# Loads ordered by readiness, row stores moved to ScalarE's queue, and one pair of score chunks moved ahead of the transposes

**Trace summary.** How to read it: one execution, slowest core, us unless ns; L and a number is a source line. 1 busy time by engine, 2 the same in 40 slices (tenths; PEclk the granted TensorE clock), 3 DMA queues, 4 the chain that set the end, 5 groups by cost and what they waited for, 6 DMA issues and landing times. The chain is left out here.

```text
span 2832.3 us, 65636 instructions
## 1 busy us (share of the span) xinstructions
PE 2786.7 (98%) x27008; PEld 1306.1 (46%) x27008; DVE 2610.8 (92%) x2728; ACT 2423.4 (86%) x4467; POOL 530.5 (19%) x559
## 2 busy tenths in 40 slices
PE   9898999999999999999999999999999999999998
PEld 7663444444444444444444444444444444445665
DVE  3478999999999999999999999999999999993886
ACT  4347999999999999999999999999999999996444
POOL 2101111111111111111111111111111111103553
PEclk9999999999999999999999999999999999999999
DMA  6655333333333333333323333333333333324551
GB/s 201 210 170 146 94 101 101 99 93 93 95 96 97 99 97 97 101 101 99 93 91 94 97 98 100 95 99 101 101 98 94 94 93 96 94 61 148 146 149 45
DMA packets 216877, 302.81 MB, mean 107 GB/s; under 512 B 33216, under 2 KB 158656, under 8 KB 210144
## 3 DMA queue, kind: packets, MB, share of 16 engines
q1 hardware_dynamic: 216576, 298.61, 34.5%
HBM read 196.29 MB, written 102.76 MB: 106 GB/s over the span
## 5 line engine op out<-in xcount | busy, mean ns | idle before, releaser
L711 DVE TENSOR_REDUCE b_chunk_max<-pair 128x1 f32<-128x1024 f32 x2048 | 2363.4, 1217 | 22.4 <-PE pair L576 13.7
L673 ACT ACTIVATE b_probs<-pair 128x512 f32<-128x512 f32 x4096 | 2217.1, 595 | 155.6 <-PE pair L593 39.1
L606 PE MATMUL pair<-b_probs,b_v 128*32 128x256 f32 x16384 | 1309.6, 391 | 5.1
L593 PE MATMUL pair<-b_q,b_k 54*128 54x512 f32 x4096 | 1258.6, 538 | 0.2 <-ACT b_probs L673 0.2
L576 PE MATMUL pair<-b_k,b_q 54*128 54x512 bf16 x4096 | 797.5, 387 | 19.3 <-DVE b_chunk_max L711 11.0
L593 PEld LDWEIGHTS pair<-b_q,b_k 54*128 54x128 f32 x4096 | 666.3, 190 | 26.7 <-issue 9.9
L576 PEld LDWEIGHTS pair<-b_k,b_q 54*128 54x128 bf16 x4096 | 195.7, 92 | 855.0 <-issue 826.0
L606 PEld LDWEIGHTS pair<-b_probs,b_v 128*32 128x32 f32 x16384 | 324.4, 108 | 518.5 <-issue 274.6
L768 POOL TENSOR_TENSOR b_v<-b_v_room,b_zeros 128x256 f32<-128x256 f32 x64 | 47.0, 734 | 1844.6 <-DMA b_v_room<-v_rows 1758.9
L1179 ACT ACTIVATE b_probs<-pair,c_b_col 128x512 f32<-128x512 f32 x128 | 77.6, 689 | 58.7 <-PE pair L1120 58.5
L753 POOL TENSOR_TENSOR b_coarse<-b_row,b_zeros 128x512 bf16<-128x512 f32 x64 | 81.8, 1279 | 80.0 <-DMA b_row<-rows 42.1
(11 more groups left out here) (65 smaller groups left out, 1004.9 us busy)
## 6 DMA issues: line engine op xcount, KB each, us to landing
fine_parts<-b_fine SPq DMA_DIRECT2D x64, 512.0 KB, 12.4
b_k<-fine_parts SPq DMA_DIRECT2D x128, 256.0 KB
rows<-a_full SPq DMA_DIRECT2D x64, 256.0 KB
b_row<-rows SPq DMA_DIRECT2D x64, 256.0 KB, 11.5
coarse_parts<-b_coarse SPq DMA_DIRECT2D x64, 256.0 KB, 8.3
b_q<-coarse_parts SPq DMA_DIRECT2D x128, 128.0 KB
b_k<-coarse_parts SPq DMA_DIRECT2D x128, 128.0 KB
b_q<-fine_parts SPq DMA_DIRECT2D x128, 128.0 KB
```

The source lines that it names most:

```text
L593: nc.tensor.matmul(banks[bank_of[head, b]], exact(k2[par][a:a + R2, t * P:(t + 1) * P]), exact(q2[par][a:a + R2, j // 2 * N:(j // 2 + 1) * ...
L606: last = nc.tensor.matmul(banks[out_bank[head]][32 * j:32 * j + VW, half * VH:(half + 1) * VH], v2[head % 2][:, t * VW:(t + 1) * VW], prob ...
L673: nc.scalar.activation(probs[:, t % PR, j * N:(j + 1) * N], banks[bank_of[head, b]], ACT.Exp).then_inc(block_read, 1)
L711: nc.vector.tensor_reduce(chunk_max[head % 2][:, c:c + 1], scores1[c % 2][:, :], AX.X, ALU.max).then_inc(chunk_read, 1)
```

**Starting point.**

| what | value |
| --- | --- |
| median of three runs | 2832.88 us |
| the profiled execution's own time | 2834.05 us |
| its span, first to last instruction | 2832.3 us |
| TensorE matmuls busy | 2786.7 us (98%) |
| VectorE busy | 2610.8 us (92%) |
| ScalarE busy | 2423.4 us (86%) |
| GpSimd busy | 530.5 us (19%) |
| mean granted TensorE clock | 0.995 |
| issue of a row store at L147 on SyncE, min/median/max | 565/893/8655 ns, 64 issues |
| first and last issue of a row store | at 12.4 and 205.9 us |
| TensorE busy from 266.8 to 275.4 us | 0.00 of 8.60 us |
| TensorE busy from 275.4 to 290.0 us | 14.60 of 14.60 us, granted clock 0.78 |
| TensorE busy from 200 to 220 us | 18.80 of 20.00 us |

**Computes.**

```python
Q, K, V = x @ Wq + bq, x @ Wk + bk, x @ Wv + bv            # split into 16 heads of 16
scores = einsum('bqhd,bkhd->bhqk', Q, K) * 16 ** -0.5
scores = scores + slopes[:, None, None] * (k_pos - q_pos)   # ALiBi
a = einsum('bhqk,bkhd->bqhd', softmax(scores), V).reshape(B, S, D) @ Wo + bo
x = layernorm(x + a)
f = gelu(x @ U1 @ V1 + b1) @ U2 @ V2 + b2                   # tanh form, rank 64, width 1024
return layernorm(x + f)
```

**Change tried.** Row stores leave SyncE's list and are issued by ScalarE after it has copied the next block's transposes. SyncE's list is reordered. The pair of chunks that came behind the transposes now comes before them on TensorE, and before `make_low` on VectorE.

```diff
-        def store_rows(sp, g):
+        def store_rows(act, g):
             b, j = divmod(g, NB)
+            act.wait_ge(full_ready, (g + 1) * QK)
             for i, (n, c) in enumerate(HALVES):
-
-                sp.wait_ge(full_ready, g * QK + i + 1)
-                sp.dma_start(rows[...], full[i][:, j * N:(j + 1) * N]).then_inc(rows_stored[j], 16)
+                act.dma_start(rows[...], full[i][:, j * N:(j + 1) * N]).then_inc(rows_stored[j], 16)
...
                 def block_ahead(g):
                     first_phase["load_block"](sp, g + NB)
-                    first_phase["store_rows"](sp, g)
                 for j in range(NB):
                     block_ahead(j)
                 load_rows(0)
                 load_rows(1)
-                first_phase["store_values"](sp, 0)
                 block_ahead(4)
                 sp.wait_ge(ones_set, 10)
-                block_ahead(5)
                 store_parts(0)
                 load_rows(2)
+                block_ahead(5)
+                first_phase["store_values"](sp, 0)
+                load_pass1(0)
                 block_ahead(6)
                 store_parts(1)
-                load_pass1(0)
+                load_rows(3)
                 block_ahead(7)
+                load_pass1(1)
                 first_phase["store_values"](sp, 1)
-                load_pass1(1)
+                block_ahead(8)
                 store_parts(2)
-                load_rows(3)
-                block_ahead(8)
...
                 first_phase["store_values"](sp, 2)
-                for g in range(3 * NB, 3 * NB + 2):
-                    first_phase["store_rows"](sp, g)
                 load_max(0)
-                for g in range(3 * NB + 2, NG):
-                    first_phase["store_rows"](sp, g)
                 load_pass1(2)
...
@@ tensor
+                    chunk_pair(g, QK - 1)
                     if g + 1 < NG:
                         first_phase["transpose_x"](pe, g + 1)
-                    chunk_pair(g, QK - 1)
@@ scalar
                     first_phase["add_bias"](act, g)
                     if g + 1 < NG:
                         first_phase["copy_turned"](act, g + 1)
+                    first_phase["store_rows"](act, g)
```

More of the change, by code:

```diff
@@ L140, in load_inputs @@
             load_block(sp, 3)
-        def store_rows(sp, g):
+        def store_rows(act, g):
             b, j = divmod(g, NB)
+            act.wait_ge(full_ready, (g + 1) * QK)
             for i, (n, c) in enumerate(HALVES):
-                sp.wait_ge(full_ready, g * QK + i + 1)
-                sp.dma_start(rows[b * H + c * HH:b * H + (c + 1) * HH, n, :, j * N:(j + 1) * N],
+                act.dma_start(rows[b * H + c * HH:b * H + (c + 1) * HH, n, :, j * N:(j + 1) * N],
                              full[i][:, j * N:(j + 1) * N]).then_inc(rows_stored[j], 16)
```

**Estimate beforehand.** TensorE was taken to set the pace in the first phase; 7.3 (wait) + 3.5 (clock) + 1 (chunk pair and list) - 1 (ScalarE's issues) = 10.8 us gained, for 2822 us, range 2813 to 2830 us.

**After the run.** Change in run time: +0.77%.

The change made the kernel slower: 2854.8 us median of four runs (2852.07 to 2858.6) against 2832.65 us of the kernel before (four runs, 2831.96 to 2833.45). The ratio is 1.0077, with a 95% interval of 1.0064 to 1.0089, or about 22 us.

A forecast was written before the change was run, and what follows sets the result against it.

The forecast's parts named there:

- ScalarE's new issues ... fit into its waits for projections: Projections: four issues a block at 0.9 us fit into ScalarE's 29.3 us of waits between 78 and 125 us.
- The 1 us charged for the last block's issues: End of projections: only the last block's ScalarE issues stand ahead of the first exponentials, charged as 1 us of loss.
- TensorE's wait for the loads of its first pass 1 chunk: Projections: the 7.3 us wait for head 0's loads vanishes, as they are issued at least 10 us earlier.
- The low clock around the stop: Two stretches around the first chunk's wait, granted clock 0.93 and 0.81: 5.2 us of clock, 3.5 us counted as gain.
- The earlier pair: Projections: the earlier chunk pair and a less jammed list recover part of TensorE's idle time, 1 us together.
- Attention keeps TensorE busy, so the gain reaches the end: Attention behind the projections: TensorE stays busy there, so the 10.8 us gained before reach the kernel's end.
- The later 8.6 us stop in the attention: At 266.8 us: stays, because its loads follow constants and maxima released by attention's own progress.
- The way to a slower kernel: Projections: ScalarE's issues held up to 8.655 us, PSUM ring fills, TensorE stops twice more: about 2840 us; slower 0.05.
- The predicted sum: Whole kernel: 7.3 us wait, 3.5 clock, 1 pair and list, less 1 for ScalarE's issues, 10.8 us gained.

**Why the prediction was wrong.**

The prediction was 2822 us, 11 us faster; the kernel took 2854.8 us, 22 us slower.

**The main cause.** The row stores, moved to ScalarE, use a second DMA queue on the same DMA engines. There they go out as soon as they are made, in the middle of the urgent transfers, all of which are on SyncE's queue, and take data rate from them. With the changed order of SyncE's list but the row stores left in it, the kernel took 2833.92 us (ratio 0.9998, 0.9988 to 1.0007); with the old order and the row stores on ScalarE, 2850.44 us (1.0056). The chunk pair's new place alone took 2836.09 against 2834.81 us. With the row stores of three batches cut to an eighth of their bytes, the number of issues and the lists unchanged, the changed kernel took 2820.44 us, level with the 2822.18 us of the kernel before under the same cut.

From 75 to 80 us, with value store and loads in the same order, SyncE's queue moved 1.80 MB where the row stores stood in its list, and 1.05 MB beside ScalarE's 0.54 MB; from 60 us to the first exponential the row stores are about the same share of the bytes before (11.5 of 27.57 MB) and after (11.98 of 30.69 MB). In the changed kernel the 2 MB value stores land in 26.5 us (median) instead of 13.3, x comes late by up to 10.0 us a block, and TensorE waits 25.9 us for transfers between 60 and 222 us instead of 7.3, with the granted clock down to 0.74 in the worst 20 us. The first exponential comes 19.7 us later, and the end 20.0 us. No run kept ScalarE's queue and held the stores back until the urgent loads had landed, so what the second queue costs apart from the earlier moment is not shown.

The Trainium skill, page "DMA: Bandwidth & Descriptors", section "Queues, rings and completion order", says that each DMA engine goes round-robin, packet by packet, between the queues that have work for it, and its section "Issuing engines are not separate DMA queues" that transfers issued by several engines run on the same 16 DMA engines and interleave. The trace agrees in what it shows: SyncE's and ScalarE's queues both move data from 71 to 85 us, and their sum, 266 GB/s, is near the 255 GB/s of SyncE's queue alone when the stores are in its list. The turn-taking itself no run here shows.

**The step that failed** was "ScalarE's new issues ... fit into its waits for projections", four issues a block of 0.9 us each. It priced the moved stores by the time that ScalarE spends on issuing them, and that time is nearly hidden: the matmuls' waits for ScalarE sum to 0.2 us in the first 340 us, although ScalarE's additions of the bias at least twice wait behind its own issues, 9.3 us in all. The 1 us charged for the last block's issues was not paid either: they end at 220.62 us, while ScalarE still waits for the first scores. What had to be priced were the 256 KB of each store, which no longer stand in line behind the urgent loads; the sum had put them at nothing. The profile before had the warning: the DMA share was 0.65 and 0.74 around the stop, and 0.82 from 60 to 80 us.

**TensorE's wait for the loads of its first pass 1 chunk was to vanish,** all 7.3 us of it, because head 0's loads would start earlier. The half about the start held: head 0's parts landed at 71.42 us, 10.8 us earlier (predicted: some 8), and their loads started at 71.30 us (predicted: near 75). The half about duration failed: the twelve loads took 22.4 us to issue instead of 6.3 us, behind a 2 MB value store and beside ScalarE's row stores, and 6.2 of the 7.3 us remained. With the row stores left on SyncE the same order took 12.9 us for them and the stop did vanish.

**Clock and chunk pair.** The low clock around the stop was counted as 3.5 us to be won. The low clock became more instead: over the five 20 us stretches between 80 and 200 us whose clock is below 1.00 (0.90, 0.85, 0.91, 0.74, 0.83) the shortfall sums to 15.4 us, against 5.2 us before, part of it inside the stops. The earlier pair by itself moved nothing that can be measured (1.0004, 0.9994 to 1.0013), where 1 us had been counted for it and a freer list.

**"Attention keeps TensorE busy, so the gain reaches the end"** held with the other sign, since the loss reached the end. The later 8.6 us stop in the attention stayed, as predicted, at 9.8 us: TensorE is busy 0.48 of the 9.00 us from 286 us.

**The way to a slower kernel** was named as ScalarE held in its issues until the PSUM ring fills, for 2840 us. The time fell on that side, but by another way: TensorE waited for data, not for ScalarE.

**Even without the second queue there was no gain that can be measured.** With the new order and the stores on SyncE, the stop at the first chunk was gone, but the first exponential came only 2.7 us earlier (199.1 against 201.8 us), and the time was that of before within its interval, which leaves room for some 3 us. TensorE waited 3.5 us for the first maxima, which were made at 172.6 us but stored at 188.84 us, behind row stores in the same list. The profile before shows that limit: the maxima are made at 179.41 us and their store goes out at 191.14 us, behind eight row stores whose issues take 18.43 us. Their store moved by 2.3 us, and the first exponential by about as much. The predicted sum, 7.3 us of stop and the rest upon it, assumed that nothing else stood close behind the stop that it removed. Cutting the row bytes in the kernel before was worth 12.3 us (2834.49 to 2822.18), so that the 2822 us of the prediction is about the time of this kernel with most row stores out of the way, not with them on another queue; that the two numbers meet is chance.

**What to carry to other kernels.**

An in-order list of transfers is also a priority list: moving bulk stores that nobody needs soon to another engine's queue frees the list but gives those stores a share of the data rate at once. Before moving a transfer, look at the DMA share of the stretch and price its bytes against what is urgent there, not only the issue time; where the engines are busy (here 0.65 to 0.82), bulk is better behind the urgent loads in the same list, which here kept the time as it was and did not improve it. After removing one stop, look for the next transfer that is just in time, here the maxima: it caps what the removed stop can give back.

**What the runs showed of the hardware.**

- A second queue did not raise the total: 266 GB/s for two queues and 255 GB/s for one over the same 14 us, 189 and 194 GB/s over the projections from 60 us on, and 318 against 365 GB/s from 75 to 80 us, when the engines were busy throughout.
- An issue is not a fixed cost: the same kind of 128 KB load at the head of a list took 0.70 us to issue in the kernel before, and right behind a 2 MB store 5.13 us (changed list, row stores on SyncE), 7.07 us (row stores on ScalarE) and, for the next head's load in the kernel before, 7.69 us. The store ahead of it is what these have in common; that the second queue adds to it is not shown. The longest issue of a load of x rose from 2.9 to 10.7 us, so a crowded queue also holds up the engine that issues.
